# Self-attention over 8 cores: one 512-column product for V and residual, deeper rings, the residual add on GpSimd, another start and another tail

## The chip, the cores and the metric

The kernel runs on the 8 cores of one Trainium2 chip. Every core has an eighth of the batch and the same weights, and none talks to another. The metric is device microseconds of the slowest core.

## The reference, cut to what matters

```python
B, N, D = 512, 64, 128          # batch, tokens of one sequence, model width
H, ATT = 8, 32                  # heads, width of a head
Q, K, V = (einsum('bnd,hdk->bhnk', x, W) for W in (W_Q, W_K, W_V))
attn = softmax(einsum('bhnk,bhmk->bhnm', Q, K) * ATT ** -0.5)
ctx  = einsum('bhnm,bhmk->bhnk', attn, V)      # heads side by side: 256 columns
out  = relu(ctx + x @ W_res)                   # 512 x 64 x 256, float32
```

## The kernel before

A core has 64 sequences, 4096 tokens. x comes in transposed (128 rows, 4096 columns), the four weights as one 128x1024 array (keys, queries, V, residual, 256 columns each). A **tile** is 128 tokens, a **pair** two tiles; 16 pairs, numbered 0 to 15, go through the engines in steps, and step s works on several pairs at once.

Every projection is made of three float32r products (`three_products`, L296 to L306): x and w are each split into a rounded part (`x_hi`, `w_hi`) and a rest (`x_lo`, `w_lo`), and lo*hi + hi*lo + hi*hi are added up in PSUM. ScalarE (ACT) rounds x (`round_x`, L514), GpSimd (POOL) subtracts to get the rest (`rest_x`, L271), VectorE (DVE) splits the weights (`split_w`, L606).

The stages of pair q:

- keys and queries of pair s+2 are projected in step s (`project_keys`, `project_queries`, L308 to L331; w stands still, 256 columns of x move). ACT copies them out of PSUM (L502 to L512); there are two buffers of each.
- scores of pair s in two halves (L347 to L361), before and behind the keys of pair s+2. There is one score buffer of two banks, so the first half of pair s+1 waits until DVE has shifted pair s (L355).
- DVE takes the row maxima (L627) and subtracts them (`shift`, L634). For the pairs in `DMA_PAIRS`, 1 to 14, it also turns the blocks (L654), ACT takes the exponential (L534), and 16 DMAs for every two pairs, 10 of SP's queue and 6 of POOL's, move the blocks into `probs_t` (L202). Pairs 0 and 15 are transposed by TensorE (PE) instead (L401, L544).
- V and residual are projected apart, with x standing still and 256 columns of w moving (`project_v` L363, `project_res` L381), each into a bank of its own. ACT copies V into `v_blocks` with four instructions (L518), a ring of three, and only then may PE project the next V (L372). The residual stays in its bank until DVE adds it (L689); the next residual waits for that (L388).
- `attend` (L413) multiplies with V five steps behind the scores. A column of ones in `v_blocks`, set by POOL (L259, L263), gives the sums. DVE inverts the sums and scales (L663, L668), adds the residual, ACT takes the relu (L553), and SP stores four tiles at a time (L215).

Nothing plans this order: each engine's program is a list of calls written out by hand in its `step`, with `CTX_STEP` (L54) saying in which step a pair is attended. Semaphores alone tie the engines to each other. In ACT's step (L565) the copy of V stands behind exponential, relu and rounding. In the start PE projects keys and queries of pairs 0 and 1 ahead of the scores of pair 0 (L494), so these wait for the second load of x. In the tail V of the last pairs goes to banks that have come free, and the residuals of the last two pairs are projected tile by tile behind the last `attend` (L486).

Of the kernel before, what the change touches and what calls it, by code (L numbers as in the profile page):

```python
# [7 lines left out]
def build_attention_program(nc: bass.Bass, x_t: bass.AP, w_t: bass.AP, out: bass.AP):  # L8

# [20 lines left out]
    F = out.shape[1]  # L30
# [11 lines left out]
    HC = 128 // ATT  # L42
    BLOCK = 32
    QB = TILE // BLOCK
    PE_FIRST, PE_LAST = 1, 1
    DMA_PAIRS = range(PE_FIRST, PAIRS - PE_LAST)
    DMA_TILES = range(2 * DMA_PAIRS.start, 2 * DMA_PAIRS.stop)
    LAST = PAIRS - 1
    LAST_PAIRS = (LAST - 1, LAST)
    LAST_TILES = [TILES - 2, TILES - 1, TILES - 4, TILES - 3]  # L50


    LAG = 5
    CTX_STEP = [3] + [q + LAG for q in range(PE_FIRST, PAIRS)]  # L54
    CTX_STEP[-2:] = CTX_STEP[:-3:-1]
    CTX_PAIR = {s: q for q, s in enumerate(CTX_STEP)}
    STEPS = PAIRS + LAG
    RAMP = LAG + 1
    SP_BLOCKS, POOL_BLOCKS = range(10), range(10, QB * QB)
    X_LOADS = [(0, PAIR), (PAIR, 3 * PAIR), (3 * PAIR, 8 * PAIR), (8 * PAIR, TOKENS)]  # L60
# [3 lines left out]
    with ctx:  # L64
# [6 lines left out]
        def sem(name):  # L71
# [16 lines left out]
        probs_t = [sb(f"probs_t{i}", [128, QB, GT, HP, BLOCK]) for i in range(4)]  # L88
        v_blocks = [sb(f"v_blocks{i}", [128, 2, TB, HP, 2, ATT + 1]) for i in range(3)]
        inv_sum = [sb(f"inv_sum{i}", [128, 2, H]) for i in range(2)]  # L90
        context_sb = [sb(f"context_sb{i}", [128, 2, F]) for i in range(2)]
# [5 lines left out]
        key_bank = bank("key_bank")  # L97
        query_bank = bank("query_bank")
        score_banks = bank("score_banks", 2)
        v_bank = bank("v_bank")  # L100
        res_bank = bank("res_bank")
# [3 lines left out]
        ctx_psum = ctx_banks[:, :].rearrange("p (u n) -> p u n", u=2)[:, :, 0:H * (ATT + 1)].rearrange(  # L105
            "p u (h e) -> p u h e", h=H)

        last_ctx = [b[:, 0:H * (ATT + 1)].rearrange("p (h e) -> p h e", h=H) for b in (key_bank, query_bank)]
# [8 lines left out]
        w_split = sem("w_split")  # L117
        x_rounded = sem("x_rounded")
# [15 lines left out]
        v_projected = sem("v_projected")  # L134
        v_copied = sem("v_copied")
        res_projected = sem("res_projected")
        last_res_projected = sem("last_res_projected")
# [13 lines left out]
        def x_load_of(q):  # L151

            return [a <= q * PAIR < b for a, b in X_LOADS].index(True)

        def key_psum(q):

            return (v_bank if q == 1 else key_bank)[:, :].rearrange("p (c n) -> p c n", c=CHUNKS)

        def query_psum(q):
            return (res_bank if q == 1 else query_bank)[:, :].rearrange("p (c n) -> p c n", c=CHUNKS)  # L160

        def v_psum(q):

            return score_bank[1] if q == LAST else v_bank[:, :]

        def res_psum(q):

            return score_bank[0] if on_scores(q) else res_bank[:, :]

        def on_scores(q):  # L170

            return q == LAST_PAIRS[0] - 2

        def last_res(t):

            return (score_bank[0], v_bank, res_bank, score_bank[1])[LAST_TILES.index(t)][:, 0:F]

        def turn_psum(t):


            if t < DMA_TILES.start:
                return ctx_banks[:, t % 2 * 512:t % 2 * 512 + 512]
            return (key_bank, query_bank)[t % 2][:, :]

        def ctx_of(q, u):
            return last_ctx[u] if q == LAST else ctx_psum[:, u]

        def turned_by_pe(t):

            return sum(i not in DMA_TILES for i in range(t + 1))  # L190

        def wait_moved(eng, t):

            uses = len(range(t // GT, DMA_TILES.start // GT - 1, -2))
            eng.wait_ge(moved[t // GT % 2], uses * 16 * len(SP_BLOCKS))
            eng.wait_ge(pool_moved[t // GT % 2], uses * 16 * len(POOL_BLOCKS))

        def first_of_group(q):

            return 2 * q % GT == 0 or q == DMA_PAIRS.start  # L200

        def move_blocks(eng, g, blocks, done):  # L202

            u = slice(max(DMA_TILES.start - g * GT, 0), min(DMA_TILES.stop - g * GT, GT))
            for i in blocks:
# [3 lines left out]
                eng.dma_start(probs_t[g % 4][to:to + BLOCK, n, u, :, :].rearrange("p u hp k -> p (u hp k)"),  # L209
# [4 lines left out]
        def _(sp):  # L214
            def store(first, tiles, done, count):  # L215

# [5 lines left out]
            def step(s):  # L222
                if s - 1 in DMA_PAIRS and (s % 2 == 0 or s == DMA_PAIRS.stop):

                    sp.wait_ge(exped, s)
                    move_blocks(sp, (s - 1) // 2, SP_BLOCKS, moved)
                done = CTX_PAIR.get(s, LAST)
                if done % 2 == 1 and done < LAST_PAIRS[0]:
                    store(2 * done - 2, GT, finished, done + 1)
# [3 lines left out]
            for i in range(1, len(X_LOADS)):  # L233
                a, b = X_LOADS[i]
                sp.dma_start(x_in[:, a:b], x_t[:, a:b]).then_inc(x_loaded[i], 16)
                if i == 1:
# [3 lines left out]
            store(LAST_TILES[0], 2, last_finished, 2)  # L240
            store(LAST_TILES[2], 1, last_finished, 3)
            store(LAST_TILES[3], 1, last_finished, 4)
            groups = TILES // GT

# [4 lines left out]
        def _(pool):  # L249
# [3 lines left out]

# [18 lines left out]

# [4 lines left out]

            def step(s):
                if s + 4 < PAIRS:
                    rest_x(s + 4)  # L280
# [502 lines left out]
```

## Time and profile before

| what | us |
|---|---|
| median of 3 runs | 123.03 (122.77 to 123.22) |
| time of the profiled execution | 123.52 |
| its slowest core's span (core 4) | 121.8 |
| spans of the eight cores | 117.5 to 121.8 |
| PE, DVE, ACT, POOL busy on core 4 | 103.8, 85.2, 72.6, 39.0 |
| granted TensorE clock, means of the cores | 0.917 to 0.991 |

The span runs from the first to the last instruction of a core. A clock of 1.00 is 2.4 GHz and 0.50 is 1.2 GHz. Line numbers are those of the kernel before; PEld is the weight load of PE, and what stands behind "<-" at the end of a row is what ended the idle time in front.

### The profile page before, as it was taken

To read this page: it belongs to the slowest core of one execution; us is meant where nothing else is said; L and a number is where in the kernel's file an instruction comes from. 1 tells how busy PE (TensorE), PEld (TensorE's weight loads), DVE (VectorE), ACT (ScalarE), POOL (GpSimd) and SP (SyncE) were. 2 spreads that over 40 slices of the span, in tenths; PEclk is the share of its full clock that TensorE was granted. 3 is DMA by queue.
4 is the path that set the end of the run, shared out by engine and by line. 5 is a ranking of instruction groups with operands and counts; after the bars stand their busy time and mean duration, and the time that the engine had idled before them with its cause. 6 is when DMAs were issued, how large, how long until landed. Compare 5 with 4: busy or idle time off the path is not lost.

```text
span 121.8 us, 5495 instructions; the slowest of 8 cores (117.5 to 121.8 us)
## 1 busy us (share of the span) xinstructions
PE 103.8 (85%) x2455; PEld 90.2 (74%) x2455; DVE 85.2 (70%) x108; ACT 72.6 (60%) x147; POOL 39.0 (32%) x78
## 2 busy tenths in 40 slices
PE   5949696699969999798979899998987699999930
PEld 2538586599859888697969797888886598898820
DVE  0655657869796978796969695969696953944850
ACT  4143337567688393949394939384898155199440
POOL 7238102742094083207420562045003535000000
PEclk9999999985999999999999999999999555799995
DMA  3795000140145036362734273516361738215174
GB/s 104 209 338 211 0 5 5 44 108 25 46 131 178 0 91 176 92 178 66 224 87 153 51 217 85 174 49 197 81 205 27 218 98 268 55 49 172 48 198 103
DMA packets 10663, 14.51 MB, mean 119 GB/s; under 512 B 2320, under 2 KB 7440, under 8 KB 10512
## 3 DMA queue, kind: packets, MB, share of 16 engines
q1 hardware_dynamic: 8960, 11.28, 30.7%
q0 software_dynamic: 1536, 2.76, 8.4%
q8 instruction: 19, 0.31, 1.1%
q10 hardware_dynamic: 144, 0.13, 0.3%
q14 instruction: 4, 0.03, 0.1%
HBM read 2.62 MB, written 4.19 MB: 56 GB/s over the span
## 4 chain that ended last, share of the span: by engine, by line
PE 49%; DVE 18%; issue 12%; ACT 12%; DMA 5%; SPq 1%; POOL 1%; POOLq 0%
PE score_banks L342 14%; PE ctx_banks L431 10%; PE v_bank L305 8%; DVE shifted L642 7%; PE res_bank L305 7%; PE key_bank L305 7%; ACT v_blocks L530 6%; DMA x_in<-x_t 5%; DVE row_max L630 4%; DVE turned L660 4%; ACT out_sb L557 2%; PE query_bank L305 2%; ACT out_sb L563 1%; ACT x_hi L516 1%; DVE out_sb L697 1%
## 5 line engine op out<-in xcount | busy, mean ns | idle before, releaser
L630 DVE TENSOR_REDUCE row_max<-score_banks 128x16 f32<-128x1024 f32 x16 | 19.6, 1225 | 19.6 <-PE score_banks L342 19.6
L209 POOL DMA_DIRECT2D probs_t<-probs x48 | 23.8, 503 | 17.8 <-ACT probs L541 17.8
L541 ACT ACTIVATE probs<-turned 128x1024 f32<-128x1024 f32 x14 | 14.8, 1059 | 23.1 <-DVE turned L660 23.1
L342 PE MATMUL score_banks<-kT,qT 32*64 32x64 f32 x1024 | 23.3, 229 | 4.5 <-DVE shifted L642 3.1
L530 ACT ACTIVATE v_blocks<-v_bank 64x256 f32<-64x256 f32 x60 | 22.9, 381 | 5.4 <-PE v_bank L305 4.8
L342 PEld LDWEIGHTS score_banks<-kT,qT 32*64 32x64 f32 x1024 | 18.8, 137 | 8.9 <-issue 3.2
L275 POOL TENSOR_TENSOR x_lo<-x_in,x_hi 128x256 fp32r<-128x256 f32 x15 | 11.0, 733 | 44.3 <-ACT x_hi L516 44.3
L431 PE MATMUL ctx_banks<-v_blocks,probs_t 128*32 128x66 f32 x960 | 19.1, 237 | 0.0
L431 PEld LDWEIGHTS ctx_banks<-v_blocks,probs_t 128*32 128x32 f32 x960 | 16.5, 120 | 2.0 <-issue 0.4
L660 DVE STREAM_TRANSPOSE turned<-shifted 128x1024 f32<-128x1024 f32 x14 | 17.4, 1246 | 0.5
L642 DVE TENSOR_TENSOR shifted<-score_banks,row_max 128x1024 f32<-128x1024 f32 x14 | 17.1, 1218 | 0.2
L305 PE MATMUL v_bank<-w_lo,x_hi 128*128 128x256 f32 x31 | 10.3, 332 | 3.2 <-ACT v_blocks L530 3.2
L671 DVE TENSOR_TENSOR context_sb<-ctx_banks,inv_sum 128x512 f32<-128x512 f32 x15 | 10.4, 692 | 0.5
L305 PE MATMUL res_bank<-w_lo,x_hi 128*128 128x256 f32 x27 | 8.9, 330 | 1.9 <-DVE out_sb L697 1.9
L305 PE MATMUL key_bank<-x_hi,w_lo 128*128 128x256 f32 x30 | 10.3, 344 | 0.1
L305 PEld LDWEIGHTS v_bank<-w_lo,x_hi 128*128 128x128 f32 x31 | 6.1, 196 | 5.1 <-ACT v_blocks L530 4.8
L305 PE MATMUL query_bank<-x_hi,w_lo 128*128 128x256 f32 x30 | 9.8, 328 | 0.0
L512 ACT ACTIVATE qT<-query_bank 128x512 f32<-128x512 f32 x15 | 8.9, 595 | 1.3 <-PE query_bank L305 1.1
L557 ACT ACTIVATE out_sb<-out_sb 128x512 f32<-128x512 f32 x14 | 8.7, 620 | 1.4 <-DVE out_sb L697 1.3
L697 DVE TENSOR_TENSOR out_sb<-res_bank,context_sb 128x512 f32<-128x512 f32 x13 | 8.9, 684 | 0.4
L507 ACT ACTIVATE kT<-key_bank 128x512 f32<-128x512 f32 x14 | 8.3, 596 | 1.4 <-PE key_bank L305 1.1
L305 PE MATMUL v_bank<-w_hi,x_hi 128*128 128x256 f32 x31 | 9.0, 290 | 0.0
(80 smaller groups left out, 182.8 us busy)
## 6 DMA issues: line engine op xcount, KB each, us to landing
probs_t<-probs SPq DMA_DIRECT2D x60, 64.0 KB
out<-out_sb SPq DMA_DIRECT2D x7, 512.0 KB, 3.8
probs_t<-probs POOLq DMA_DIRECT2D x36, 64.0 KB
x_in<-x_t SPq DMA_DIRECT2D x1, 1024.0 KB, 9.4
x_in<-x_t SPq DMA_DIRECT2D x1, 640.0 KB, 7.3
probs_t<-probs SPq DMA_DIRECT2D x20, 32.0 KB
probs_t<-probs POOLq DMA_DIRECT2D x12, 32.0 KB
w_in<-w_t SPq DMA_DIRECT2D x2, 128.0 KB, 2.8
```

What stands on the lines that cost most here:

```text
L209: eng.dma_start(probs_t[g % 4][to:to + BLOCK, n, u, :, :].rearrange("p u hp k -> p (u hp k)"), probs[g % 2][BLOCK * n:BLOCK * n + BLOCK, c ...
L275: nc.gpsimd.tensor_tensor(x_lo[:, c], x_in[:, c], x_hi[:, c].bitcast(fp32), ALU.subtract).then_inc(x_split, 1)
L305: last = nc.tensor.matmul(psum, stationary, moving, start=(n == 0), stop=(n == 2))
L342: last = nc.tensor.matmul(score[j][N * b:N * b + N, u, 2 * c + i, :], qT[q % 2][rows, c, tok], kT[q % 2][rows, c, tok], start=True, stop=True)
L431: last = nc.tensor.matmul(ctx_of(q, u)[BLOCK * n:BLOCK * n + BLOCK].rearrange("p (j hp) e -> p j hp e", j=2)[:, :, hp, :], probs_t[t // GT ...
L530: last = nc.scalar.activation(v_blocks[q % 3][64 * j:64 * j + 64, :, b, :, j, 0:ATT], v[:, :, j, :, :], ACT.Copy)
L541: nc.scalar.activation(probs[2 * q // GT % 2][:, :, u, :].rearrange("p c u k -> p c (u k)"), turned[q % 2][:, :, :], ACT.Exp, scale=SCALE) ...
L557: nc.scalar.activation(o, o, ACT.Relu).then_inc(finished, 1)
L630: nc.vector.tensor_reduce(out=row_max[q % 2][:, :], in_=score_banks[:, :].rearrange("p (h k) -> p h k", k=N), axis=AX.X, op=ALU.max).then_ ...
L642: last = nc.vector.tensor_tensor(shifted[q % 2][:, :].rearrange("p (kh h k) -> p h kh k", kh=2, h=2 * H), score_banks[:, :].rearrange("p ( ...
L660: nc.vector.transpose(turned[q % 2][:, :, :].rearrange("p c q -> p (c q)"), shifted[q % 2][:, :]).then_inc(turns_made, 1)
L671: nc.vector.tensor_tensor(context_sb[q % 2][:, :, :].rearrange("p u (h k) -> p u h k", h=H), ctx_psum[:, :, :, 0:ATT], inv_sum[q % 2][:, : ...
```

## The change

V and residual become one product of 512 columns a tile into `vr_banks` (two banks). ACT copies both out: V into a ring of five `v_blocks`, the residual into a ring of five `res_sb`, in the step after. POOL adds the residual; ACT still takes the relu. `context_sb` has four buffers instead of two, `probs_t` three instead of four. ACT's step begins with that copy. The DMA pairs are 1 to 13, and 14 and 15 are transposed by PE. V and residual of the last pairs are projected in steps 14 to 16, all copied out, and `add_before_last`, `add_last` on DVE end the kernel; the last store is issued by ACT. In the start the scores of pair 0 stand ahead of keys and queries of pairs 1 and 2, x is loaded in five parts, POOL splits the weights of V and residual, and ACT copies the keys of pair 1. POOL's step puts the add first, then the DMAs, then the rest of x.

```diff
-    X_LOADS = [(0, PAIR), (PAIR, 3 * PAIR), (3 * PAIR, 8 * PAIR), (8 * PAIR, TOKENS)]
+    DMA_PAIRS = range(1, PAIRS - 2)
+    VR_PAIRS = {q + 2: [q] for q in range(PAIRS - 4)}
+    VR_PAIRS.update({LAST - 1: [LAST - 3, LAST - 2], LAST: [LAST - 1], LAST + 1: [LAST]})
+    CTX_PAIRS = {q + 5: [q] for q in range(PAIRS - 6)}
+    CTX_PAIRS.update({LAST: [LAST - 5, LAST - 4], LAST + 1: [LAST - 3, LAST - 2, LAST - 1, LAST]})
+    COPY_VR = {q + 3: [q] for q in range(PAIRS - 4)}
+    COPY_VR.update({LAST: [LAST - 3, LAST - 2, LAST - 1]})
+    V_RING, R_RING, C_RING, P_RING = 5, 5, 4, 3
+    X_LOADS = [(0, PAIR), (PAIR, 2 * PAIR), (2 * PAIR, 4 * PAIR), (4 * PAIR, 8 * PAIR), (8 * PAIR, TOKENS)]
...
         @block.sync
...
+                for q in CTX_PAIRS.get(s, []):
+                    if q % 2 == 1 and q < LAST:
+                        store(2 * q - 2, GT, finished, q + 1)
...
         @block.gpsimd
+            def split_vr_weights():
+                cols = slice(2 * F, 4 * F)
+                pool.wait_ge(w_loaded[2], 16)
+                in_turn(nc.gpsimd.tensor_copy(w_hi[:, cols], w_in[:, cols]))
+                nc.gpsimd.tensor_tensor(w_lo[:, cols], w_in[:, cols], w_hi[:, cols].bitcast(fp32),
+                                        ALU.subtract).then_inc(vr_weights_split, 1)
+            def add_residual(q):
+                i, u = q // 2 % 2, slice(q % 2 * 2, q % 2 * 2 + 2)
+                if q % 2 == 0 and q >= 4:
+                    pool.wait_ge(stored[i], q // 4 * 16)
+                pool.wait_ge(scaled, q + 1)
+                nc.gpsimd.tensor_tensor(out_sb[i][:, u, :], res_sb[q % R_RING][:, :, :],
+                                        context_sb[q % C_RING][:, :, :], ALU.add).then_inc(added, 1)
             def step(s):
-                if s + 4 < PAIRS:
-                    rest_x(s + 4)
+                for q in CTX_PAIRS.get(s, []):
+                    if q < LAST - 1:
+                        add_residual(q)
+                if s % 2 == 0 and s - 1 in DMA_PAIRS:
+                    pool.wait_ge(exped, s)
+                    move_blocks(pool, (s - 1) // 2, POOL_BLOCKS, pool_moved)
+                if s + 4 < PAIRS:
+                    rest_x(s + 4)
             set_zeros()
             rest_x(1)
             set_ones()
             rest_x(2)
+            split_vr_weights()
             rest_x(3)
...
         @block.tensor
+            def project_vr(q):
+                if q == 0:
+                    pe.wait_ge(vr_weights_split, 1)
+                    pe.wait_ge(queries_copied, 2)
+                elif q == LAST - 2:
+                    pe.wait_ge(queries_copied, PAIRS)
+                elif q == LAST - 1:
+                    pe.wait_ge(vr_copied, q - 1)
+                elif q == LAST:
+                    pe.wait_ge(exped, q)
+                else:
+                    pe.wait_ge(vr_copied, q)
                 for u in range(2):
+                    last = three_products(vr_psum(q)[:, u, :], slice(2 * F, 4 * F),
                                           slice(q * PAIR + u * TILE, q * PAIR + u * TILE + TILE), True)
+                last.then_inc(vr_projected, 1)
+            def attend(q):
+                pe.wait_ge(vr_copied, q + 1)
+                if q not in DMA_PAIRS:
+                    pe.wait_ge(exped, q + 1)
+                elif q == DMA_PAIRS.start or q % 2 == 0:
+                    wait_moved(pe, q // 2)
+                if 1 <= q < LAST - 1:
+                    pe.wait_ge(scaled, q)
...
             def step(s):
+                if s < LAST:
+                    for q in CTX_PAIRS.get(s, []):
+                        attend(q)
+                    first_scores(s)
+                    if s == LAST - 1:
+                        project_vr(LAST - 3)
+                    elif s > 0:
+                        project_keys(s + 2)
+                    second_scores(s)
+                    if s == 1:
+                        transpose(0)
+                    if s == 0:
+                        for q in (1, 2):
+                            project_keys(q)
+                            project_queries(q)
+                    elif s == LAST - 1:
+                        project_vr(LAST - 2)
                     else:
+                        project_queries(s + 2)
+                        for q in VR_PAIRS.get(s, []):
+                            project_vr(q)
+                elif s == LAST:
+                    attend(LAST - 5)
                     first_scores(s)
+                    project_vr(LAST - 1)
                     second_scores(s)
+                    attend(LAST - 4)
+                    transpose(LAST - 1)
+                else:
+                    attend(LAST - 3)
+                    transpose(LAST)
+                    project_vr(LAST)
+                    for q in (LAST - 2, LAST - 1, LAST):
+                        attend(q)
...
         @block.scalar
+            def copy_vr(q):
+                act.wait_ge(vr_projected, q + 1)
...
+                if q >= V_RING:
+                    act.wait_ge(attended, 2 * (q - V_RING) + 2)
+                    act.wait_ge(added, q - R_RING + 1)
...
+                nc.scalar.activation(res_sb[q % R_RING][:, :, :], vr_psum(q)[:, :, F:2 * F],
+                                     ACT.Copy).then_inc(vr_copied, 1)
             def step(s):
+                for q in COPY_VR.get(s, []):
+                    copy_vr(q)
                 if s - 1 in DMA_PAIRS:
                     exp(s - 1)
+                elif s >= 1:
+                    exp_turned_by_pe(s - 1)
+                for q in CTX_PAIRS.get(s - 1, []):
+                    finish(q)
                 if s + 4 < PAIRS:
                     round_x(s + 4)
+                if 1 <= s < LAST - 1:
                     copy_keys(s + 2)
                     copy_queries(s + 2)
             round_x(0)
+            copy_queries(0)
             round_x(1)
-            copy_queries(0)
             round_x(2)
-            copy_queries(1)
+            for q in (1, 2):
+                copy_keys(q)
+                copy_queries(q)
             round_x(3)
...
+            act.wait_ge(last_finished, 3)
+            act.dma_start(out[(TILES - 1) * TILE:, :], out_sb[1][:, GT - 1, :]).then_inc(stored[1], 16)
...
         @block.vector
             def scale_context(q):
+                if q >= C_RING:
+                    dve.wait_ge(added, q - C_RING + 1)
...
+            def add_before_last():
+                q = LAST - 1
                 dve.wait_ge(scaled, q + 1)
+                dve.wait_ge(stored[1], q // 4 * 16)
...
             def step(s):
+                now = CTX_PAIRS.get(s, [])
+                if now:
+                    context(now[0])
+                maxima(s)
+                shift(s)
+                if s in DMA_PAIRS:
+                    turn_blocks(s)
+                for q in now[1:]:
+                    context(q)
...
+            for q in (LAST - 3, LAST - 2, LAST - 1):
+                context(q)
+            add_before_last()
+            invert_sums(LAST)
...
```

## Rows read from the trace of the kernel before

**Rows 1.** Span and granted clock of core 4; then a wait on it: total, times, longest

```profile
core 4: 121.8 us, clock 0.931
...
PEld v_bank L305 <- ACT v_blocks L530: 4.8, 8, 0.9
```

**Rows 2.** Timeline of core 4: ACT over a steady step, and PE's row behind it

```profile
60.25 1.06 ACT L541 ACTIVATE probs<-turned 128x1024 f32<-128x1024 f32 x1 [2.05 <-DVE turned L660]
...
62.04 1.56 ACT L530 ACTIVATE v_blocks<-v_bank 64x256 f32<-64x256 f32 x4
...
63.65 0.39 PE L305 MATMUL v_bank<-w_lo,x_hi 128*128 128x256 f32 x1 [0.69 <-ACT v_blocks L530]
...
64.11 0.59 ACT L512 ACTIVATE qT<-query_bank 128x512 f32<-128x512 f32 x1
```

**Rows 3.** Core 4's chain of waits, a step in which PE hardly waited: start, us, what

```profile
35.48 0.69 PE score_banks L342 x32
...
38.61 0.72 PE v_bank L305 x6
...
40.04 1.07 PE ctx_banks L431 x64
41.11 0.62 PE score_banks L342 x32
```

**Rows 4.** The same chain: the maxima of pairs 1, 2, 6 and 14 on DVE

```profile
16.69 1.23 DVE row_max L630
...
21.60 1.24 DVE row_max L630
...
43.33 0.04 DVE row_max L630
...
93.70 0.03 DVE row_max L630
```

**Rows 5.** Timeline of core 4: warm-up weight loads, PE transposes, POOL beside DVE, scaling, SP's moves, last relus

```profile
2.10 0.15 PEld L493 LDWEIGHTS v_bank<-zeros 128*128 128x128 bf16 x1 [0.28 <-issue]
2.52 0.15 PEld L493 LDWEIGHTS v_bank<-zeros 128*128 128x128 bf16 x1 [0.28 <-issue]
...
16.55 0.85 PEld L407 LDWEIGHTS ctx_banks<-identity,shifted 128*128 128x128 f32 x8
...
18.71 0.73 POOL L275 TENSOR_TENSOR x_lo<-x_in,x_hi 128x256 fp32r<-128x256 f32 x1 [5.98 <-ACT x_hi L516]
...
19.20 1.25 DVE L660 STREAM_TRANSPOSE turned<-shifted 128x1024 f32<-128x1024 f32 x1
...
66.77 0.69 DVE L671 TENSOR_TENSOR context_sb<-ctx_banks,inv_sum 128x512 f32<-128x512 f32 x1
...
92.91 7.40 SPq L209 DMA_DIRECT2D probs_t<-probs  x10
...
116.50 1.41 ACT L563 ACTIVATE out_sb<-out_sb 128x256 f32<-128x256 f32 x4 [2.14 <-DVE out_sb L710]
```

**Rows 6.** Timeline of the start: three rows of core 4, the last of core 1

```profile
7.70 0.60 ACT L512 ACTIVATE qT<-query_bank 128x512 f32<-128x512 f32 x1
...
8.49 1.19 POOL L266 MEMSET v_blocks<- 64x16 f32 x6
...
10.29 0.73 POOL L275 TENSOR_TENSOR x_lo<-x_in,x_hi 128x256 fp32r<-128x256 f32 x1
...
8.70 1.19 POOL L275 TENSOR_TENSOR x_lo<-x_in,x_hi 128x256 fp32r<-128x256 f32 x1
```

**Rows 7.** Busy us of PE, PEld, DVE, ACT, POOL, then clock; core 4 late, core 0 steady

```profile
95.00:101.00 6.00, 5.42 (x106) 4.91 (x107) 4.52 (x6) 1.58 (x2) 2.81 (x7) 0.50 0.51 146
101.00:105.00 4.00, 4.00 (x101) 3.48 (x101) 2.07 (x3) 2.17 (x5) 1.25 (x3) 0.50 0.71 226
...
29.60:94.00 64.40, 59.51 (x1557) 52.24 (x1556) 52.95 (x62) 45.31 (x92) 21.19 (x39) 1.00 0.41 119
```

**Rows 8.** DMA issues: median us from issue to landing

```profile
out<-out_sb SPq DMA_DIRECT2D x7, 512.0 KB, 3.8
```

More of the change, by code:

```diff
@@ L170, in on_scores @@
[L170 to L200, printed above, removed]
+            return (vr_banks if q == 1 else kq_banks)[:, 512:1024].rearrange("p (c n) -> p c n", c=CHUNKS)
+        def vr_on_kq(q):
+            return q in (LAST - 2, LAST)
@@ new lines, in vr_psum, with turn_psum, ctx_of, turned_by_pe @@
+        def vr_psum(q):
+            return (kq_banks if vr_on_kq(q) else vr_banks)[:, :].rearrange("p (u n) -> p u n", u=2)
+        def turn_psum(q):
+            return {0: ctx_banks, LAST - 1: kq_banks, LAST: score_banks}[q]
+        def ctx_of(q):
+            banks = vr_banks if q == LAST - 1 else ctx_banks
+            return banks[:, :].rearrange("p (u n) -> p u n", u=2)[:, :, 0:H * (ATT + 1)].rearrange(
+                "p u (h e) -> p u h e", h=H)
+        def turned_by_pe(q):
+            return 2 * sum(i not in DMA_PAIRS for i in range(q + 1))
@@ L239, in _ @@
                 step(s)
[L240 to L242 removed]
+            store(TILES - 4, 2, last_finished, 1)
+            store(TILES - 2, 1, last_finished, 2)
             groups = TILES // GT
@@ new lines, in attend @@
+            def attend(q):
[6 more added lines that the diff above has]
+                    pe.wait_ge(scaled, q)
+                elif q == LAST:
+                    pe.wait_ge(scaled, q - 1)
+                for u in range(2):
+                    for hp in range(HP):
+                        for n in range(QB):
+                            last = nc.tensor.matmul(
+                                ctx_of(q)[BLOCK * n:BLOCK * n + BLOCK, u].rearrange(
+                                    "p (j hp) e -> p j hp e", j=2)[:, :, hp, :],
+                                probs_t[q // 2 % P_RING][:, n, 2 * q % GT + u, hp, :],
+                                v_blocks[q % V_RING][:, u, n // 2, hp, :, :], start=True, stop=True)
+                    last.then_inc(attended, 1)
@@ L600, in _, with split_w @@
                 step(s)
-            for t in LAST_TILES:
-                finish_last(t)
+            copy_vr(LAST)
+            finish(LAST - 3)
+            finish(LAST - 2)
+            for u in range(3):
+                finish_last(u)
+            act.wait_ge(last_finished, 3)
+            act.dma_start(out[(TILES - 1) * TILE:, :], out_sb[1][:, GT - 1, :]).then_inc(stored[1], 16)
         @block.vector
         def _(dve):
-            def split_w(part, first, last):
-                cols = slice(first * F, last * F)
+            def split_w(part):
+                cols = slice(part * F, part * F + F)
                 dve.wait_ge(w_loaded[part], 16)
```

331 lines of the change are left out of this document (85 added, 246 removed).

## The prediction

> **What bounds the kernel now.** I read the spans first, then the waits, then the timeline of one steady step, then the chain of waits. The slowest core, 4, spans 121.8 us at a mean clock of 0.931 [rows 1]. In the waits the one that repeats inside the steps is PE's: eight times it stands before V until ACT has copied the last V, 4.8 us in all [rows 1]. The timeline shows why: ACT takes exponential, relu and rounding first and starts the copy at 62.04; it ends at 63.60 and PE's V begins at 63.65 [rows 2]. The delay reaches the scores, and with them DVE. The maxima of pairs 6 and 14 lie 50.37 us apart, 6.30 a step [rows 4]. The step in which PE hardly waits runs from 35.48 to 41.11, of which 0.07 is a wait: 5.56 of PE work [rows 3]. Earlier, before any pair is attended, a step takes 4.91 [rows 4]: scores, maxima, shift and scores again, with one score buffer. So the steady step is PE's work plus 0.7 us lost to ACT's order.
>
> Behind the last of these maxima PE waits again, and then the clock is 0.50 from 95 to 105 [rows 7]: ten us at half speed.
>
> M1, M2 and so on are the starts of the maxima of pairs 1, 2 and so on; I put the sum together between them.
>
> **The steady steps.** *PE.* V and residual now are twelve products of 256 columns in 1.43 us, 0.119 each [rows 3]; they become six of 512. No row has 512 columns at 2.4 GHz. From below: the warm-up's 512 columns were 0.42 apart at 1.2 GHz [rows 5], so 0.21 at twice the clock and 1.28 for six. From above: each costs two of 256, 1.43. I take 1.29, since float32r at 256 columns already runs near one column a cycle and the rest looks like a price per instruction. The step becomes 5.42 (5.56 at the other end).
>
> *ACT.* It gains one copy of 128x512; the copy of the queries, same shape and source, takes 0.59 [rows 2]. One step's work runs back to back from 60.25 to 64.70, 4.45 [rows 2]; with the copy it is 5.04, under 5.42. The copies of V and residual now come first in ACT's step, 2.15 us after the product ends, and PE needs them only behind attend, scores, keys and queries, 1.07 [rows 3] + 0.62 + 0.91 + 0.62 + 0.75 = 3.97 later (the last four from the rest of the chain's 5.56). Cover: 1.8 us. If it is gone, PE waits as today.
>
> *DVE* loses the add of about 0.69 a step, which today stands between maximum and shift. The score loop of 4.91 stays below 5.42.
>
> *POOL* gains an add of 128x512. Nearest row: 0.73 for 128x256 [rows 5]; so 1.46. The ends are 0.73 (a price per instruction alone) and 2.4 (twice the slowest such row, 1.19 on core 1 [rows 6]); the steady rows all are near 0.73. It starts when DVE has scaled. Behind it stand the six moves (about 3 us in every second step) and the rest of x: 1.46 + 3 + 0.73 = 5.2 in the worse step. The rest of x is wanted two steps later. The add also takes over the wait for the store of four pairs earlier, and the moves queue behind it; a store lands 3.8 us after issue [rows 8], over a step ahead. The Trainium skill, "SBUF — State Buffer", section "SBUF: two separate sides", says that DVE and GpSimd share a port pair that one instruction holds whole; by it the add could hold up DVE. The row decides otherwise here: POOL's subtraction at 18.71 ran into the transposition at 19.20, and both took their usual 0.73 and 1.25 [rows 5]. By the rule the maxima would wait up to 0.7 for the add's end, of which the slack of the score loop (5.42 - 4.91) takes 0.5: 0.2 a step, 1.8 us in all. I take nothing.
>
> *SP* is untouched, but its time shrinks: ten moves take 7.40 [rows 5], a store 0.6, 8.0 of 10.84 in two steps. Moved blocks are wanted 15.2 us after their exponential; issue 7.4 and some 4 for landing fit. Three `probs_t` instead of four cost nothing, since a group is read out five steps after its exponential.
>
> Pairs 6 to 13: M6 to M13 is 7 x 5.42 = 37.9.
>
> **The start.** The scores of pair 0 no longer wait for x of pair 1: they come right behind the copy of the first queries, and this copy no longer behind the rounding of pair 1 as at 7.70 [rows 6]. That gain isn't kept, as the scores of pair 1 now stand behind keys and queries of pairs 1 and 2, and these behind POOL. POOL sets ten strips of ones instead of six, 0.20 each [rows 6], 0.8 more, and its first subtraction comes 0.2 later as ACT rounds x of pair 1 behind the copy. The rest of pair 2 starts at 10.29 [rows 6] + 1.0 = 11.3 and ends at 12.05. Keys and queries of pair 2: 1.6, to 13.7. ACT copies them and rounds x of pair 3 (1.15), POOL subtracts (0.73): 15.6. POOL's split of the weights, 0.5 to 1.4 for the copy (from its memsets and its subtraction) and 1.46, ends by 15 and is covered. Keys of pair 3 and the second scores: 1.6, so M1 is at 17.3, where it was 16.69 [rows 4]: **+0.6**. Two zero fills more on POOL (1 us each) end before x arrives. ACT's copy of the keys of pair 1 instead of DVE's stands in the idle of pair 2's wait.
>
> M1 to M6: three steps of 4.92 and two of 5.42, 25.6, against 26.64 [rows 4], in which a fall of the clock cost about 1: **-1.0**.
>
> **Steady:** M6 to M14. Step 14 is short in work, but its product for pair 12 follows that for pair 11 after attend and half the scores, 1.7, while ACT needs 2.15: PE waits 0.47, and M13 to M14 is 6.1. 37.9 + 6.1 = 44.0 against 50.37: **-6.3**.
>
> **The tail.** From M14 PE does product 13 (1.29), attend 10 (1.07), scores with product 14 (2.6): M15 is 5.2 on. Attend 11 and eight transposes (0.85 [rows 5]) end 1.95 later. Attend 12 wants pair 11 scaled, and DVE does that behind maximum, shift and two small operations: 3.5 after M15. Nothing hides these 1.6. Or attend 12 waits for the last moves, 7.4 of issue and 3 to 4 of landing behind ACT's exponential of pair 13: 0.65 more. From there: attend, transposes, product 15 and three attends, 1.07 + 0.85 + 1.29 + 3 x 1.07 = 6.4. DVE scales (0.26 + 0.69) and comes to `add_before_last`, which waits for the store of pairs 10 and 11 from its buffer. ACT's relus of 10 and 11 stand behind the exponentials of pair 15, end 7.4 after M15, and the store lands 3.8 later, at 11.3; without it the add could start 9.8 after M15. Then add 0.69, inversion, two scalings, two adds, the last relu: 2.9. From the last relu (117.9 [rows 5]) to the span's end are 3.9 today. M15 to the end: 11.3 + 2.9 + 3.9 = 18.1, and 18.75 with the late moves. M14 to the end: 24.0, against 121.8 - 93.7 = 28.1, in which the slow clock is: **-4.1**.
>
> **Sum.** +0.6 - 1.0 - 6.3 - 4.1 = -10.8. This is a core whose clock never falls. The slowest of eight won't be that lucky: PE idles 1.6 and 1.2 us in the start and 1.6 in the tail. I add 2.2 for one fall early (about 1) and a short one in the tail: **-8.6**. The profiled execution took 123.52, 1.7 above its span, and becomes 114.9; the median is 0.5 below it, so **114.4 us**.
>
> **The rivals.**
>
> *ACT becomes the bound.* For: the margin is 5.42 - 5.04, and ACT waits for PE, DVE and POOL in every step. With 0.9 of such waits, little more than PE's 0.7 of today, a step is 5.9, and nine add 4.3: 118.7. Against: its waits fall on the product and the keys alone. Chance 0.14.
>
> *The clock.* The starved start and the wait in the tail take PE to 1.2 GHz for as long as [rows 7] show, ten us each. Ten us of full work lose five; in the start half lies beside waits. 3 + 5 less the 2.2 counted: about 120. For it: here too the fall followed a wait of PE; against: the steady part is denser than before. Chance 0.11.
>
> *SP's queue, slower than before.* Moves and store of two steps take 8.0. Should denser traffic stretch a move from 0.74 to over 1.22 us, then moves and store alone need 12.8 for two steps, and over nine steps the 9 us are lost; every further 0.1 a move costs 4.5. Nothing hides it, as attend waits for the moves. At 1.3 it gives 127. Against: the ten moves of 7.40 ran while the DMA was 0.51 busy [rows 5, 7], above this trace's 0.41 of the steady part. Chance 0.03.
>
> *The clock in the dense stretch isn't full.* If all eight cores work without pause and the grant stays below 1.00 all along, PE's 5.42 grows. At a grant of 0.81 it is 6.7, nine steps add 11.5, the loop and the tail 4: 130. On core 0 the grant was 1.00 with PE busy 59.51 of 64.40 us [rows 7], so 0.03. The Trainium skill, "TensorE: Matmul & The Clock Gate", Part 1, tells of such a limit at 13/16 under the load of several cores; by it the kernel before should have shown it too, and no row does.
>
> *The wide product saves nothing:* 5.56 a step, 115.7; this lies in the forecast's range.
>
> **How the numbers follow.** The forecast, 111.5 to 117, has 0.65; ACT 0.14, the clock 0.11, SP 0.03, the dense clock 0.03, better than 111.5 0.04. The range runs from 111.0 (no fall, no late moves: 111.5, less half a us of tail) to 119.0 (ACT's case); outside are SP, the dense clock and most of the clock's case. A measurement here tells 0.3% from no change. Slower takes SP's and the dense clock's cases but 0.01, same that and 0.01 of the clock's: faster 0.93, same 0.02, slower 0.05.
>
> **What would show it.** Right: no wait of PE for the copy of V from pair 5 on, maxima 5.4 apart, the six wide products in 1.3 us, keys of pair 3 waiting for POOL, DVE waiting for a store ahead of its last adds. Wrong: ACT without idle time, PE waiting for moves, or a product of 512 at 0.24.

## The result and the profile after

The kernel with the change takes 116.88 us (median of 4 runs, 115.51 to 117.28) against 123.12 before in the same session (122.77 to 123.31): a ratio of 0.946, 95% interval 0.940 to 0.953. In some executions of either kernel a part of the cores runs longer and at a lower clock; the ratios here leave these executions out, the medians and spans don't. The forecast was 114.4, its range 111.0 to 119.0. The profiled execution took 116.54. Its spans and clocks, to set beside [rows 1]:

```profile
core 0: 114.7 us, clock 0.975
core 1: 110.5 us, clock 0.981
core 2: 110.2 us, clock 0.985
...
core 6: 114.5 us, clock 0.974
```

The quickest core is 4.5 us ahead of the slowest. I take core 0 through the stretches of the forecast (us; M1 and so on are maxima again; the forecast's span is its 121.8 - 8.6):

| stretch | before, core 4 | forecast | after, core 0 |
|---|---|---|---|
| start to M1 | 16.69 | 17.3 | 20.49 |
| M1 to M6 | 26.64 | 25.6 | 26.40 |
| M6 to M14 | 50.37 | 44.0 | 45.38 |
| M14 to the end | 28.1 | 24.0 | 22.43 |
| allowance for falls of the clock | | 2.2 | |
| span | 121.8 | 113.2 | 114.7 |

The maxima behind the table, from the timeline of core 0, DVE; they answer to [rows 4]:

```profile
20.49 1.23 DVE L553 TENSOR_REDUCE row_max<-score_banks 128x16 f32<-128x1024 f32 x1 [6.30 <-PE score_banks L320]
...
46.89 1.23 DVE L553 TENSOR_REDUCE row_max<-score_banks 128x16 f32<-128x1024 f32 x1 [0.87 <-PE score_banks L320]
...
52.40 1.22 DVE L553 TENSOR_REDUCE row_max<-score_banks 128x16 f32<-128x1024 f32 x1 [0.88 <-PE score_banks L320]
...
92.27 1.22 DVE L553 TENSOR_REDUCE row_max<-score_banks 128x16 f32<-128x1024 f32 x1 [2.21 <-PE score_banks L320]
```

From M1 to M6 core 0 takes 0.8 more than the forecast: M2 comes 5.55 behind M1 instead of 4.92, with a granted clock of 0.50 from 21 to 23, and the rest is the step of 5.51.

**The steady step** is 5.51: on all eight cores the steps from M6 to M12 are 5.49 to 5.52. The next, to M13, is 5.97 and 6.25 on cores 5 and 4, as PE pauses for 0.2 and 0.5 where the profile shows nothing that it waits for. Six steps of core 0 in the windows (busy PE, PEld, DVE, ACT, POOL, then clock, DMA), against core 0 in [rows 7]:

```profile
52.41:85.43 33.02, 33.02 (x877) 27.67 (x878) 27.16 (x31) 29.06 (x60) 19.98 (x30) 1.00 0.49 144
```

PE is busy for all of the 33.02; ACT works 4.84 a step, DVE 4.53. The wait for ACT of [rows 1, 2] is left once, 0.58, at pair 12. One wide product in PE's timeline, to set beside [rows 3]: six rows 0.23 apart, 1.47 until attend begins.

```profile
64.09 0.40 PE L283 MATMUL vr_banks<-w_lo,x_hi 128*128 128x512 f32 x1
64.33 0.40 PE L283 MATMUL vr_banks<-w_hi,x_lo 128*128 128x512 f32 x1
...
65.24 0.39 PE L283 MATMUL vr_banks<-w_hi,x_hi 128*128 128x512 f32 x1
65.56 1.14 PE L383 MATMUL ctx_banks<-v_blocks,probs_t 128*32 128x66 f32 x64
```

**The start** is where the cores part. Core 0's timeline:

```profile
0.81 5.14 POOL L223 MEMSET v_blocks<- 128x1056 f32 x5 [0.29 <-POOLq L665]
...
3.97 1.07 DVE L536 CAST w_hi<-w_in 128x256 fp32r<-128x256 f32 x1 [2.76 <-DMA w_in<-w_t]
...
5.55 0.58 PE L283 MATMUL kq_banks<-x_hi,w_lo 128*128 128x256 f32 x1 [1.12 <-DVE w_lo L538]
...
9.29 2.35 PE L320 MATMUL score_banks<-kT,qT 32*64 32x64 f32 x64 [0.69 <-ACT qT L444]
...
16.22 0.41 PE L283 MATMUL kq_banks<-x_hi,w_lo 128*128 128x256 f32 x1
16.43 0.41 PE L283 MATMUL kq_banks<-x_lo,w_hi 128*128 128x256 f32 x1
...
18.80 0.39 PE L283 MATMUL kq_banks<-x_hi,w_lo 128*128 128x256 f32 x1 [1.17 <-POOL x_lo L236]
```

And the same rounding on core 2:

```profile
3.72 0.29 DVE L536 CAST w_hi<-w_in 128x256 fp32r<-128x256 f32 x1 [2.51 <-DMA w_in<-w_t]
```

POOL's five zero fills follow each other at 1.03 us. DVE's first rounding takes 0.29 on core 2 and 1.07 on core 0, where it begins 0.25 later. On the eight cores, those that begin at 3.40 to 3.72 all end at 4.01, those that begin at 3.85 to 4.02 (cores 0, 3, 4, 6) end at 5.04: one fill later. PE, done with its seven products on zeros, idles 1.12, and on core 0 then goes on with products 0.21 apart until 16.6, against 0.12 later. In the windows of this core from 21 to 23 the granted clock is 0.50, and there the same products are 0.21 apart too. So I read the start as the lower level of the clock, 1.2 GHz, through eleven us, the last seven of them without an idle stretch. M1 lies between 16.6 and 20.5 (mean of the cores 18.3; before, 15.1 to 19.1, mean 16.4).

**The tail**, core 0:

```profile
101.37 1.14 PE L383 MATMUL ctx_banks<-v_blocks,probs_t 128*32 128x66 f32 x64 [1.50 <-DVE context_sb L590]
...
109.69 0.69 DVE L609 TENSOR_TENSOR out_sb<-res_sb,context_sb 128x512 f32<-128x512 f32 x1 [1.14 <-DMA out<-out_sb]
...
111.70 0.75 ACT L494 ACTIVATE out_sb<-out_sb 128x256 f32<-128x256 f32 x2 [0.66 <-DVE out_sb L614]
```

Both waits that the forecast named are there. From the last relu's end, 112.45, to the span's end are 2.25, where 3.9 had been taken from before; on the other cores of this run they are 2.2 to 4.0.

### The profile page after: what moved, and what is told of

It is laid out like the page before. It is cut to its first block, busy times and chain, and to the rows that moved or that the text cites. A ratio compares the mean times of both kernels' runs of the same rounds, so it can differ in the third digit from the quotient of the medians.

```text
span 114.7 us, 5316 instructions; the slowest of 8 cores (110.2 to 114.7 us)
## 1 busy us (share of the span) xinstructions
PE 100.7 (88%) x2367; PEld 83.1 (72%) x2367; DVE 74.1 (65%) x88; ACT 81.0 (71%) x164; POOL 58.1 (51%) x94
## 4 chain that ended last, share of the span: by engine, by line
PE 73%; DVE 9%; DMA 6%; ACT 6%; issue 3%; POOL 1%; DVEq 0%; ACTq 0%
PE kq_banks L283 26%; PE score_banks L320 18%; PE vr_banks L283 17%; PE ctx_banks L383 10%; DMA out<-out_sb 4%; DVE row_max L553 3%; DMA w_in<-w_t 3%; DVE shifted L564 2%; PE ctx_banks L366 2%; ACT v_blocks L461 1%; ACT qT L444 1%; DVE w_hi L536 1%; ACT probs_t L478 1%; ACT out_sb L487 1%; ACT out_sb L494 1%
## 5 line engine op out<-in xcount | busy, mean ns | idle before, releaser
L553 DVE TENSOR_REDUCE row_max<-score_banks 128x16 f32<-128x1024 f32 x16 | 19.6, 1224 | 26.1 <-PE score_banks L320 26.1
L252 POOL TENSOR_TENSOR out_sb<-res_sb,context_sb 128x512 f32<-128x512 f32 x14 | 18.0, 1287 | 29.6 <-DVE context_sb L590 27.5
L461 ACT ACTIVATE v_blocks<-vr_banks 64x256 f32<-64x256 f32 x56 | 21.5, 384 | 9.6 <-PE vr_banks L283 9.1
L283 PE MATMUL kq_banks<-x_hi,w_lo 128*128 128x256 f32 x60 | 21.1, 351 | 2.4 <-POOL x_lo L236 1.2
L283 PE MATMUL kq_banks<-x_lo,w_hi 128*128 128x256 f32 x60 | 18.3, 306 | 0.0
L283 PE MATMUL kq_banks<-x_hi,w_hi 128*128 128x256 f32 x60 | 18.1, 302 | 0.0
L283 PEld LDWEIGHTS kq_banks<-x_hi,w_lo 128*128 128x128 f32 x60 | 12.7, 211 | 5.1 <-DVE w_lo L538 2.0
L283 PEld LDWEIGHTS kq_banks<-x_lo,w_hi 128*128 128x128 f32 x60 | 12.7, 211 | 0.1
L283 PEld LDWEIGHTS kq_banks<-x_hi,w_hi 128*128 128x128 f32 x60 | 12.7, 212 | 0.0
L283 PE MATMUL vr_banks<-w_lo,x_hi 128*128 128x512 f32 x28 | 11.2, 401 | 0.6 <-ACT res_sb L463 0.6
L283 PE MATMUL vr_banks<-w_hi,x_lo 128*128 128x512 f32 x28 | 11.0, 393 | 0.0
(61 smaller groups left out, 121.5 us busy)
```

The source lines that it names most:

```text
L252: nc.gpsimd.tensor_tensor(out_sb[i][:, u, :], res_sb[q % R_RING][:, :, :], context_sb[q % C_RING][:, :, :], ALU.add).then_inc(added, 1)
L283: last = nc.tensor.matmul(psum, stationary, moving, start=(n == 0), stop=(n == 2))
L461: nc.scalar.activation(v_blocks[q % V_RING][64 * j:64 * j + 64, :, b, :, j, 0:ATT], v[:, :, j, :, :], ACT.Copy)
L553: nc.vector.tensor_reduce(out=row_max[q % 2][:, :], in_=score_banks[:, :].rearrange("p (h k) -> p h k", k=N), axis=AX.X, op=ALU.max).then_ ...
```

## The experiments

As a program ends with its slowest core, I give beside the median the mean of all core spans in all runs of a kernel, and the largest of them; for the changed kernel 112.56 and 115.4 (4 runs). The ratio is to the kernel before, run beside each.

| run | median | ratio (95%) | mean span | largest |
|---|---|---|---|---|
| e1_late_fills | 115.64 | 0.937 (0.927 to 0.947) | 111.57 | 114.6 |
| e2_late_ones | 117.02 | | 112.02 | 115.4 |
| e3_copy_late | 130.66 | | 124.06 | 130.2 |
| e4_two_narrow | 115.95 | 0.948 (0.942 to 0.955) | 112.72 | 115.4 |
| e5_add_on_dve | 116.67 | 0.949 (0.938 to 0.961) | 112.45 | 115.0 |
| e6_keys_first | 118.57 | 0.965 (0.953 to 0.976) | 113.60 | 116.9 |
| e7_tail_order | 115.50 | 0.945 (0.931 to 0.959) | 112.42 | 114.8 |
| e8_start | 117.19 | 0.946 (0.934 to 0.957) | 111.46 | 116.3 |
| e10_start_as_before | 116.40 | 0.946 (0.936 to 0.956) | 112.70 | 115.9 |
| e11_warm | 114.96 | 0.937 (0.931 to 0.943) | 112.50 | 113.6 |
| e12_start_warm | 113.32 | 0.925 (0.919 to 0.931) | 111.15 | 112.2 |
| e13_before_warm | 123.43 | 1.014 (0.994 to 1.034) | 119.11 | 123.5 |

**What made the step shorter.** Three parts were taken back one at a time. First ACT's order: its copies of V and residual stand behind exponential, relu and rounding again.

```diff
-                for q in COPY_VR.get(s, []):
-                    copy_vr(q)
...
+                if s < LAST - 1:
+                    for q in COPY_VR.get(s, []):
+                        copy_vr(q)
```

> ACT copies V and residual behind exponential, relu and rounding, as it did with V before, up to step 13; rings, wide product and POOL's add stay. Theory (ACT's order was what held PE): PE waits for the copy again in steps 6 to 13 and a step goes from 5.50 to 6.1 or more (copy of 2.2 us that starts 1.9 us later, of which PE has some 1.8 in hand): at least 8 x 0.3, time 119.5 to 123. Rival (rings and the residual's own buffer bring the gain, the order doesn't matter): a step stays at 5.5 and the time within 0.7 of the changed kernel.

130.66, above the 119.5 to 123 that the theory gave. PE's wait for ACT is back, six times in the waits of core 4, and larger:

```profile
PE vr_banks L283 <- ACT res_sb L463: 7.6, 6, 1.5
```

The mean clocks of the cores fall with it, to 0.935 on three of them. But the clock isn't all of the 13.8: on core 2, where the granted clock is 1.00 from M6 to M13, a step between them takes 6.35 instead of 5.51, and the span is 121.5. So the order is a necessary part of the gain. The deeper rings and the copy of the residual out of its bank weren't taken back; whether the order alone would have done it is not shown.

Then the wide product, as two of 256 columns:

```diff
-                    last = three_products(vr_psum(q)[:, u, :], slice(2 * F, 4 * F),
+                    for i in range(2):
+                        last = three_products(vr_psum(q)[:, u, i * F:i * F + F], slice((2 + i) * F, (3 + i) * F),
```

> V and residual as two products of 256 columns each into the same two banks, copied as in the changed kernel. Theory (the price is per column): six products of 512 take 1.38 in the changed kernel, twelve of 256 took 1.43 before: a step 5.55 to 5.58 instead of 5.50, 16 pairs of at most 0.08, so 0.5 to 1.3 us more, 117.4 to 118.2. Rival (the price is per instruction, as the prediction had it: 1.29 against 1.43): 0.14 a pair, 1.3 to 2.2 more.

The maxima are 5.56 apart instead of 5.51; twelve products take 1.52 until attend begins, six take 1.47:

```profile
59.86 0.28 PE L283 MATMUL vr_banks<-w_lo,x_hi 128*128 128x256 f32 x1
...
61.38 1.14 PE L384 MATMUL ctx_banks<-v_blocks,probs_t 128*32 128x66 f32 x64
```

So the wide products save 0.05 a step, as the theory had it, and 0.4 over eight steps. The time doesn't show it: 115.95 is below the changed kernel's 116.88, not at the 117.4 to 118.2 of the theory.

Then the residual's addition, on DVE again:

```diff
             def context(q):
                 invert_sums(q)
                 scale_context(q)
+                if q < LAST - 1:
+                    add_residual(q)
```

> One part undone: the residual is added by VectorE behind the scaling of the context, as before, for pairs 0 to 13; the wide product, the copies and the rings stay. Theory (ScalarE had been the bound, and the step is now TensorE's 5.51 us): VectorE's step becomes 1.22 + 1.22 + 1.25 + 0.69 + 0.69 = about 5.1 to 5.4 us with its small instructions, still under 5.51; the steady step stays 5.5, the mean span of the cores stays within 0.5 us of 112.6, the median 115.5 to 117.5. Rival (the move of the add from VectorE to Pool is what made the step shorter): the step goes to 5.8 or more, the median to 121 or more.

The step stays 5.50 to 5.51. DVE is then nearly without idle time, its maximum following 0.09 behind the addition:

```profile
61.83 0.69 DVE L619 TENSOR_TENSOR out_sb<-res_sb,context_sb 128x512 f32<-128x512 f32 x1
62.61 1.23 DVE L550 TENSOR_REDUCE row_max<-score_banks 128x16 f32<-128x1024 f32 x1
```

The move to POOL is worth nothing by itself; the theory held.

**The start.** Two fills and their strips of ones put behind POOL's remainder of x of pair 3, and, apart from that, the strips alone:

```diff
-                for v in v_blocks:
+                for v in v_blocks[:3]:
...
             rest_x(3)
+            set_late()
```

> The zero fills and strips of ones of V blocks 3 and 4 move behind POOL's subtraction for pair 3. Theory (the port): POOL's fills, which now run to 5.96 us instead of 3.86, hold up DVE's first rounding of weights on the cores whose weights land after about 3.8 us; four of eight cores show it at 1.02 to 1.19 us instead of 0.29 to 0.61, their first key product comes at 5.55 instead of about 4.5 to 4.8, and on three of them the clock then stays at 1.2 GHz until 14 to 16 us. By it every core rounds in under 0.65, the first product is at 4.5 to 4.9 on all, and the maxima of pair 1 start near 16 on most cores instead of 16.6 to 20.5; time 1.5 to 3.5 us below the changed kernel, 113.4 to 115.4. Rival (POOL's own chain): only the 0.7 us of four strips count; the slow roundings stay, time 0.7 below, 116.2. Rival (the clock's luck): slow starts appear whatever the fills, time within 0.5.

> Only the four strips of ones for V blocks 3 and 4 move behind POOL's subtraction for pair 3; all five zero fills stay in front. Theory (the port): some cores still show the first rounding at over 1 us and the first product at 5.55, so the slowest core hardly gains: 0 to 1 us below the changed kernel, 115.9 to 116.9, and the spread of the cores stays about 4 us. Rival (POOL's own chain): as much as with the fills moved too, since the strips are what stands in that chain.

With the late fills the first rounding takes 0.29 to 0.40 on all eight cores, also where it begins late (core 1; it begins later than on core 0 above):

```profile
4.01 0.29 DVE L548 CAST w_hi<-w_in 128x256 fp32r<-128x256 f32 x1 [2.80 <-DMA w_in<-w_t]
```

With only the strips late it takes 0.75 to 1.01 on four cores. So it is the fills that hold it. The time follows only in part: 115.64, at the edge of the theory's 113.4 to 115.4. On core 0 of e1_late_fills, where PE idles only 0.38 ahead of its first product, the products are still 0.21 apart until 16, and M1 is at 19.8; on core 1, after the same idle, M1 is at 16.4. So the hold is one part of the loss and PE's rate another. The mean span falls by 1.0 with fills and strips late and by 0.5 with the strips alone, which leaves about 0.5 to the fills; single runs of the changed kernel have means between 112.1 and 113.3.

The order of scores and keys, as before the change:

```diff
-            project_keys(0)
-            project_queries(0)
+            for q in range(2):
+                project_keys(q)
+                project_queries(q)
```

> One part undone: keys and queries of pair 1 are computed ahead of the scores of pair 0 again. Theory (the second maximum M1 hangs on Pool's row of jobs and on TensorE's rate in the start, not on this order): M0 comes 1.4 to 2.6 us later than in the changed kernel, M1 (16.6 to 20.5 us there) stays within 0.5 on like cores, the mean span within 0.6 us of 112.6. Rival (the new order is itself what brought part of the gain, or what made M1 late): M1 moves by 1.5 us or more to either side, and the span with it.

Nearer to the rival: the mean M1 is 19.6, the mean span 1.0 higher. But the best core has M1 at 16.7, as in the changed kernel; the others lose it by PE's rate. PE now stands ahead of the keys of pair 1 (core 5):

```profile
8.48 0.39 PE L283 MATMUL vr_banks<-x_hi,w_lo 128*128 128x256 f32 x1 [1.86 <-POOL x_lo L236]
```

and on core 4, from 10.8, products are 0.21 apart until after 16. In the changed kernel the first scores stand in this place, and PE doesn't wait there; I take that for what the new order brings.

Order and late fills together, meant as the start before the change:

> The whole start as before the change, the rest as in the changed kernel: keys and queries of pair 1 ahead of the first scores, only three zero fills and their strips of ones in front (the other two fills behind Pool's remainder of x of pair 3). Theory (what the forecast lost, it lost between the span's start and the third maximum M2: in the changed kernel the mean of M2 over the cores is 23.5 us, in the kernel before 21.5): mean M2 comes back to about 21.5, the mean span falls from 112.6 by about 2 to 110.6, the median to 114 to 115.5. Rival (M2 hangs on the rate at which TensorE happens to start on each core, and neither fills nor order decide it): mean M2 and the mean span as in the changed kernel within 0.6 us.

This theory fell: mean M2 was 24.2 and the mean span 112.7. The start wasn't quite the one before either: ACT still rounds x of pair 1 behind the copy of the first queries, POOL's remainder comes at 7.59 (6.21 on the quickest core before), and PE waits 1.86 for it.

POOL's jobs and PE's scores in a third order (the fills late, the remainder of pair 3 ahead of the weights, both halves of the scores of pair 1 ahead of keys 2 and 3):

```diff
-            split_vr_weights()
             rest_x(3)
+            split_vr_weights()
...
-                        project_keys(s + 2)
+                        project_keys(2 if s == 1 else s + 2)
```

> Pool's jobs in the start in another order: three zero fills and their strips of ones in front as before the change, the other two fills with their strips in its step 1, the remainder of x of pair 3 ahead of the rounding of the V weights, and on TensorE both halves of the scores of pair 1 ahead of the keys of pairs 2 and 3. Theory (M1 is late because TensorE's keys of pairs 2 and 3 stand ahead of the second half of the scores and wait for Pool's remainders of x, 0.8 and 1.17 us, and because five fills hold VectorE's first rounding): M1 at about 13.7 us where TensorE runs at full rate (16.6 in the changed kernel), mean span 109.5 to 111, median 112 to 114.5. Rival (what comes after M1 waits for the same remainders, so the gain is given back by M3): M1 earlier, but M4 and the span within 0.6 us of the kernel with late fills (111.6).

M1 comes at 13.9 to 14.5 on seven cores, as the theory had it, but M2 6.6 behind it instead of 4.9, as PE waits for ACT's copy of queries 2 and does keys and queries of pair 3 first. Mean span 111.46: the rival's price. In the traced run the longest span, 113.8 on core 6, is that of a core that stays at the lower rate (M1 at 17.3); the largest of all, 116.3, lies in a run without a trace.

So I filled PE's idle stretch itself: ten products on zeros instead of seven, in the changed kernel, in the kernel with the third order, and in the kernel before.

```diff
-    WARM_UPS = 7
+    WARM_UPS = 10
```

> The changed kernel with ten products on zeros ahead of the first key product instead of seven, at 0.43 us each, so that TensorE works until about 5.5 us, when the remainder of the weights is there on the late cores, instead of standing idle 1.12 us. Theory (cores whose TensorE stood idle ahead of the first product go on at half rate, 0.41 us per product of 256 columns, until about 14 to 16 us): first maximum M0 at 9.3 to 10 on nearly all cores instead of 8.8 to 11.7, M1 at 16.6 to 18 everywhere, mean span 111.5, largest span 113.5, median 114.5 to 115.5. Rival (the rate at the start does not hang on that idle stretch): M0 and M1 as wide as before, and the span the same or up to 1 us more.

> The kernel with Pool's jobs in the other order and both halves of the scores of pair 1 ahead of keys 2 and 3, with ten products on zeros instead of seven. Theory (its slow cores, with spans of 114 to 116 beside 110 to 111 on the others, are those that start at half rate): spans 109.5 to 112 on nearly all cores, median 112.5 to 114. Rival: the slow cores stay, median 116 to 118.

> The kernel before the change with ten products on zeros instead of seven. Theory (the rate of TensorE in the start is a matter of its own that both kernels have; with it settled in both, the change is worth what its steps add up to): M1 at 15.0 to 16.5 us on all cores instead of 15.1 to 19.1, the median 0.5 to 2 us below the kernel before, and the kernel with the change and ten such products (114.96) stays 6 to 7.5 us below it. Rival (before the change the steady part falls to the lower rate again after the start, so a settled start is worth nothing): median within 0.5 us of the kernel before.

In the changed kernel it settles the start. Core 0, whose rounding ends at 5.04 as before:

```profile
1.27 4.45 PE L428 MATMUL vr_banks<-zeros 128*128 128x512 bf16 x10 [1.27 <-DVE zeros L632]
5.55 0.58 PE L283 MATMUL kq_banks<-x_hi,w_lo 128*128 128x256 f32 x1
5.94 0.39 PE L283 MATMUL kq_banks<-x_lo,w_hi 128*128 128x256 f32 x1
...
6.40 0.28 PE L283 MATMUL kq_banks<-x_lo,w_hi 128*128 128x256 f32 x1
6.51 0.28 PE L283 MATMUL kq_banks<-x_hi,w_hi 128*128 128x256 f32 x1
```

By 7 us all eight cores run at 0.12 a product, M1 is at 16.6 to 17.9 (mean 17.3), and no span of 48 exceeds 113.6. The slowest core decides: 114.96 (the intervals of the two ratios still overlap).

The mean span isn't the 111.5 of the theory but 112.50, as in the changed kernel, and the tail is why. In the mean of the traced cores M14 comes at 88.7 instead of 90.1, but M15 to the end takes 18.4 instead of 17.0. In the last attend PE pauses ahead of its last two products, on every core, for 1.2 to 2.2 us in which the profile shows nothing that it waits for ("issue"; core 1):

```profile
104.13 1.13 PE L383 MATMUL ctx_banks<-v_blocks,probs_t 128*32 128x66 f32 x62
107.45 0.30 PE L383 MATMUL ctx_banks<-v_blocks,probs_t 128*32 128x66 f32 x2 [2.19 <-issue]
```

DVE's last inversion waits for these two products, 1.45 on core 1. Both changed kernels with ten products (e11, e12) have this pause on all cores. In the changed kernel with seven the longest such pause behind M15 is 0.6, on core 4, and the kernel before has none with seven or with ten. Its cause stays open.

Ten products also do two things at once: they fill the stretch, and they make PE work longer ahead of the keys. On cores 5 and 7 of the changed kernel PE goes from the zeros to the keys without an idle stretch and is still at 0.21 a product until 6.7 and 7.2. Which of the two settles the start wasn't separated.

With the third order ten products give the best version here, 113.32, with these spans at the two ends:

```profile
core 0: 111.6 us, clock 0.988
...
core 3: 110.2 us, clock 0.985
```

In the kernel before the same edit shows no gain (123.43; 123.47 beside it), as the rival had it. M1 still lies between 15.4 and 19.2, not within the theory's 15.0 to 16.5: the rate falls again, ahead of the keys of pair 1 (core 5):

```profile
9.63 0.39 PE L305 MATMUL v_bank<-x_hi,w_lo 128*128 128x256 f32 x1 [2.09 <-POOL x_lo L275]
9.85 0.36 PE L305 MATMUL v_bank<-x_lo,w_hi 128*128 128x256 f32 x1
10.01 0.42 PE L305 MATMUL v_bank<-x_hi,w_hi 128*128 128x256 f32 x1
10.23 0.41 PE L305 MATMUL v_bank<-x_hi,w_lo 128*128 128x256 f32 x1
```

and later steps are long too: M5 to M6 takes up to 7.9, M14 to M15 up to 8.0.

**The tail.** The addition that waited for a store, moved behind inversion and scaling of the last pair:

```diff
-            add_before_last()
             invert_sums(LAST)
             for u in range(2):
                 scale_last(u)
+            add_before_last()
```

> VectorE's add for the second-last pair stands behind the inversion and the scaling of the last pair, instead of ahead of them. It waited 1.14 us for a store there. Theory (that wait lies on the path of the end): the time from M15 to the end falls from 16.85 us by 0.5 to 1.1, the mean span to about 111.7. Rival (the last store is bound by what follows, or the wait hides beside the last products): under 0.3 us.

The wait is gone, and DVE's last addition ends 0.5 earlier behind M15 in the mean of the eight cores (1.1 on core 0). But M15 to the end stays 17.1 (17.0 in the changed kernel), since the last relu's end is followed by 3.5 to the span's end instead of 3.0 (2.7 to 4.0 and 2.2 to 4.0 on the single cores). The rival held; that three stores then stand closer together I take for the reason, and haven't tested it.

## Why the prediction was right and wrong

*Right: what bound the kernel, and what removed it.* PE's wait for ACT was the bound, it comes back when ACT's new order is undone (e3; the rings' share is untested), PE becomes the bound with ACT and DVE below it, and neither the move of the addition (e5) nor ACT's extra copy costs time. The add on POOL took 1.29 (1.46 taken), ten moves 7.80 (7.40). The 0.5 of wait at pair 12 (0.58), the waits of attend 12 (1.50; 1.6 taken) and of the addition before the last (at M15 + 11.8; 11.3) came as told.

*Mis-sized: the wide product.* I took 1.29 for six, between 1.28 and 1.43; it is 1.38 by the pitch of 0.23. The missing 0.09 is the whole difference between the step of 5.42 and 5.51. The Trainium skill, "TensorE: Matmul & The Clock Gate", section "Back-to-back issue gap", gives N/2.4 + 2.5 ns for a single product, 0.216 us at 512 columns, and 131 ns for a sustained stream. Neither is what the row shows, and the row decides: 0.23. M13 to M14 took 6.84 instead of 6.1: its two products 3.06 instead of 2.58, the wait 0.1 more; 0.15 is left open.

*Failed: "Two zero fills more on POOL (1 us each) end before x arrives."* I named x as the work that hides them and looked at POOL's own queue alone. They hold DVE's first rounding, which comes with the weights at 3.4 to 4.0, not with x. By the Trainium skill, "SBUF — State Buffer", section "SBUF: two separate sides", DVE and GpSimd share a port pair that one instruction holds whole. The trace agrees for a rounding beside a fill: on all eight cores it ends at 4.0 or 5.04, on the fills' grid of 1.03. I had set the rule aside on a row with another pair of operations, a subtraction beside a transposition.

*Mis-sized with it: "one fall early (about 1)".* On the slowest core the late first product (1.0) and the lower rate behind it put M1 3.2 behind the forecast, and 3.9 behind the best core. The forecast's M1 of 17.3 is what the cores show in the mean once the idle stretch is filled (e11). The clock's rival had the loss in the right place, but as a fall behind a wait; here the rate doesn't rise until 16.6, and why not on this core stays open. The chain behind M1 (keys of pair 3 wait for POOL, 1.17) was as told.

*Too high: the tail*, by 1.6: the moves weren't late (0.65), and on core 0 the last store landed 1.65 sooner than that of before, which was its luck: on cores 4 and 5 it took 3.9 and 4.0. M15 and the addition behind it came 0.4 and 0.5 late. This and the allowance of 2.2 made up for most of the start, so that 114.9 for the profiled execution became 116.54 and no more. That the sum was nearer than its terms is luck too.

## What to carry to other kernels

Where a job is put at the head of an idle engine, look for what it can hold up on another engine and comes due while it runs, not only at that engine's own queue. Price an idle stretch of PE ahead of its first products by the rate of the products behind it, on the slowest core, and fill it: three more products on zeros took the largest span from 115.4 to 113.6 here. It paid here only where no later wait let the rate fall again: in the kernel before it brought nothing. And look at the end as well as at the start: the pause in the last attend took from the mean span what the start had gained.

## What the runs showed of the hardware

In all eight kernels with five fills in front, DVE's first rounding ended at 4.00 to 4.13 where it began by 3.84, and at 5.03 to 5.05 where it began later. PE's products stayed 0.21 apart for up to eleven us on some cores and not on others after the same idle stretch: after 1.12, core 4 of the changed kernel is at 0.12 from 6.1 and core 0 only from 16.6; after 0.38, core 1 of e1_late_fills from 5.5 and core 0 only from 16. What decides it stays open. The windows' granted clock doesn't show this: for 14 to 16 us of core 0 of the changed kernel it prints 1.00, and from 21 to 23 it prints 0.50, while the products are 0.21 apart in both. So in the start the rate is to be read from the products.

```profile
14.00:16.00 2.00, 2.00 (x11) 1.00 0.04 12
21.00:23.00 2.00, 2.00 (x12) 0.50 0.00 0
```
